# Two selective-scan passes on eight cores: eight buffers for pieces, products for gathered rows in steps 10 to 12, first searches apart, the bias added earlier and four banks for the last products

## The chip, the cores and the metric

One Trainium2 chip, all 8 of its cores, one launch. Each core runs the same program on its own inputs. The metric is the device time in microseconds of the slowest core, as the median of several executions. Nothing is exchanged between the cores.

## What is computed

The input x is 2 images of 256 channels and 64 x 64 = 4096 pixels. The reference, cut to what matters:

```python
x1 = x.reshape(B, C, H * W)
x1 = einsum('ij,bcj->bci', spiral_eye, x1).transpose(0, 2, 1)      # a permutation of the 4096 tokens
x2 = flip(x1, axis=1)                                              # the same tokens backwards
m1 = mamba(layernorm(x1), in_proj, conv_w, ..., out_proj)          # direction 1, own weights
m2 = mamba(layernorm(x2), ...)                                     # direction 2, own weights
out1 = einsum('ij,bcj->bci', despiral_eye, m1...)                  # another permutation
out2 = einsum('ij,bcj->bci', despiral_r_eye, m2...)                # a third one
out = conv_w @ concatenate([out1, out2]) + conv_b                  # 512 -> 256 channels

def mamba(u):
    x, z = split(u @ in_proj)                                      # 256 -> 2 x 512
    x = silu(causal convolution of x with 4 taps + conv_b)
    dt, Bs, Cs = split(x @ x_proj)                                 # 16, 16, 16
    delta = softplus(dt @ dt_w + dt_b)
    h = h * exp(delta * A) + (delta * x) * B                       # 512 channels x 16 states, 4096 steps
    y = (h * C summed over the 16 states) + x * D
    return (y * silu(z)) @ out_proj
```

The three "eye" inputs are 4096 x 4096 matrices of float32 that are permutations. The kernel may not take that for granted: it finds the place of the one in each row, gathers by it, and also counts the zeros of every row, so that it can fall back on dense products when a matrix is no permutation (it never does with these inputs).

## The kernel before

**Who does what.** Four cores share an image. Each runs both directions of the scan over all 4096 tokens, and finishes a quarter of the output pixels (1024 tokens, 8 tiles of 128). The tokens of a direction are cut into 8 chunks of T = 512, so there are 16 units (UNITS; 0 to 7 are direction 1, 8 to 15 direction 2). A unit has 16 steps (STEPS_PER_UNIT): half of the 512 channels (2 blocks of 128) by 2 of the 16 states in each, so 4 blocks of 128 x 512 numbers a step. A step is numbered g = 16 n + s.

**A step, engine by engine.**
- SyncE (`sync_program`) issues the load of the rows of B for step g (`load_b`, L658, 512 KB written: two rows of `bc_scr` copied to 128 partitions, two buffers) and of C for step g-1 (`load_c`, L667, four buffers), then pieces of the eye matrices (`load_piece`, L596) and stores. All of these go through one queue, in program order, and SyncE waits in that order too.
- GpSimd (POOL, `gpsimd_program`) multiplies u = delta * x by B into one of RING = 5 buffers `hb` (L1267, 128 x 2048), after `pool.wait_ge(summed, g - RING + 1)`: the buffer is free when TensorE has summed step g-5. Then it multiplies by C one or two blocks of step g-3 (`times_c`, L1198). Twice a unit it makes u (L1207). It also issues the indirect gathers (L1216, L1225, L1239, L1244, L1302) and multiplies gathered rows by silu(z) (`gate`, L1231).
- ScalarE (ACT, `scalar_program`) makes exp(delta * A) of each block in a PSUM bank (L1132), copies the last state out (L999, L1006), and takes every product of TensorE out of the PSUM banks (`take`). It works strictly in the order of the program.
- VectorE (DVE, `vector_program`) runs the scan of each block (L1334), multiplies by C the blocks that POOL doesn't (L1340), and in steps 9 and 14 finishes delta of the next unit (`step_sizes`, L1313).
- TensorE (PE, `tensor_program`) sums over the states: each block of step g-3 is transposed and added in PSUM (`sum_block`, L809). A unit also has the products of the next unit: x0 to x3 (L775) in steps 0 and 1, the convolution c0 to c3 (L785) in 2 to 5, proj (L791) in 7, d0 and d1 (L796) in 8, d2 and d3 in 13. Twice a unit x * D is added (`skips`, L823, in steps 3 and 11).

**The products' two banks.** All products other than the sums share the two banks of `g_ps` in turn, in the order of the list `plan.products`. In `make`, a product waits until ACT has taken the product two places before it; where that was a "d", it waits for more:

```python
            if at >= 2:

                pe.wait_ge(taken, at - 1)
                was, m = plan.products[at - 2]
                if was[0] == "d":
                    pe.wait_ge(delta_ready, KI * m + int(was[1]) + 1)
```

`delta_ready` is raised by `step_sizes` on DVE. `MAKE = (2, 0, 9, 0)` says that a step's first two products stand ahead of its sums on PE, and the others behind two blocks of them; `GRAB = (0, 0, 1, 9)` says at which of its four blocks ACT takes them.

**The searches.** Tile i of 128 rows of an eye matrix is 4 pieces of 512 KB. The product ("f", i) (`make`, L727) multiplies them with the numbers of the places. Tiles 0 to 7 are found in the prologue; `find_steps` gives the step of each other one (FIND_AT): spiral tiles 8 to 11 in steps 1, 3, 5, 7 of unit 0, then one in every four steps up to unit 5; then the 16 despiral tiles in steps 7 and 15 of units 6 to 13. Two steps behind a search POOL gathers its rows, three behind DVE takes their moments, four behind ACT normalises them, and ("n", i) (L733) turns them in step 12 (TURN_AT). ACT counts the zeros of each piece (`count`, L976). `STREAM` is the order of the pieces, those that are searched and those read again only to be counted; they go through EYE_RING = 6 buffers, and `reload_steps` sets the step at which SyncE loads piece j: RELOAD = 3 steps behind the use of piece j - EYE_RING. Four products w0 to w3 (L742) of each direction fold conv_w into out_proj, in steps 11 and 12 of unit 0.

**The products for gathered rows.** For each output tile e the kernel gathers the normalised rows (`gather_z`, Z_ROWS_AT, L1216), turns them ("a", L748), makes z ("z", L753), gathers the rows of y (`gather_y`, Y_ROWS_AT, L1225), gates them (`gate`, GATE_AT), turns them ("y", L757), and multiplies by the folded out_proj ("o", L761) into `got`. For direction 1 this is spread over units 7 to 15, one tile a unit; `after_scan_products` gives the steps (POST_AT): y in 12, o and a in 14, z in 15.

**The end.** Behind the last step ACT takes the sums, SyncE stores them to `y_scr`, POOL gathers the rows of direction 2 (L1302, 8 tiles) and then adds the bias to `got` (L1306, 128 x 2048); DVE gates the 8 tiles (L1395); PE turns each (L853) and multiplies it (L864) into one of two banks of `y_ps`; DVE adds `got` (L1400); SyncE stores. The third and later products wait for the add two before (`if e >= 2: pe.wait_ge(out_ready, e - 1)`), and DVE has all its gates ahead of its adds.

## Time and profile before

| | before |
|---|---|
| runs | 1994.24, 1996.18, 2000.38 us; median 1996.18 us |
| profiled execution | 1998.4 us; span of its slowest core (core 7) 1996.6 us, spans of all cores 1975.7 to 1996.6 us |
| mean granted TensorE clock | 0.794 to 0.805 on the eight cores |
| busy, core 7 | POOL 1732.6 us (87%), DVE 1715.2 (86%), ACT 1447.8 (73%), PE 1366.6 (68%) |
| DMA | 463.22 MB, mean 232 GB/s |
| chain that ended last | POOL 35%, DMA 20%, issue 17%, PE 15%, DVE 7%, ACT 5% |

The program counts its time from the first to the last instruction of a core (the span); the execution's own time is 1.8 us longer than the span of its slowest core. In the span, core 7 spends 115.5 us before the first L1267 of POOL (the prologue), 1829.6 us in the 256 steps up to the end of the last one (115.5 to 1945.1), and 51.5 us behind it. Unit n begins with POOL's L1267 of step 16 n. By these starts, units 0 to 15 of core 7 begin at 115.5, 237.1, 346.5, 458.8, 573.7, 685.5, 799.6, 913.8, 1028.1, 1145.6, 1264.1, 1378.3, 1493.3, 1609.0, 1723.2 and 1835.5 us.

In the rows further down, "idle before <- X" names what released an engine that waited; "issue" is a wait for which the profile shows no releaser.

### The profile page before, as it was taken

Reading aid. Unit: us, or ns where it says so; the run is one execution under the profiler, and the core shown is the slowest. Engines: PE = TensorE matmul, PEld = TensorE weight load, DVE = VectorE, ACT = ScalarE, POOL = GpSimd, SP = SyncE. Lnnn points to the kernel's source line nnn. Section 1 sums busy time; section 2 is a strip of 40 time slices with the busy share of each in tenths; the row PEclk is TensorE's granted clock in tenths of the full one; section 3 lists DMA queues with packets and bytes.
Section 4 is the critical chain, followed back from the end, with each engine's and each line's share of the span. In section 5 each row is a group of like instructions: output and inputs, shape, how many; then the busy total and the mean of one; then the engine's idle time right before and its main releaser. Section 6 shows DMA issues by size and latency. Waiting matters only on the chain.

```text
span 1996.6 us, 25042 instructions; the slowest of 8 cores (1975.7 to 1996.6 us)
## 1 busy us (share of the span) xinstructions
PE 1366.6 (68%) x7554; PEld 938.9 (47%) x7554; DVE 1715.2 (86%) x1891; ACT 1447.8 (73%) x3194; POOL 1732.6 (87%) x671
## 2 busy tenths in 40 slices
PE   1766686868677786758576576867757686776665
PEld 1334555545444554435354454545444454445444
DVE  0068899999989999889898998989899998999993
ACT  3467777877868787778777786777778777786752
POOL 0078899999999999999899898899989989999993
PEclk9968896879778786978778697878868787787787
DMA  9769788998989889788888887787878888787552
GB/s 261 246 180 279 213 252 254 256 241 240 257 251 254 236 247 246 223 245 245 232 247 239 224 237 224 232 252 229 243 244 237 224 223 268 220 244 225 172 161 78
DMA packets 149888, 463.22 MB, mean 232 GB/s; under 512 B 19920, under 2 KB 41680, under 8 KB 149744
## 3 DMA queue, kind: packets, MB, share of 16 engines
q1 hardware_dynamic: 141072, 444.59, 77.4%
q0 software_dynamic: 5120, 10.52, 1.7%
q10 hardware_dynamic: 3552, 6.42, 0.9%
q8 instruction: 62, 1.02, 0.2%
q14 instruction: 82, 0.67, 0.1%
HBM read 434.20 MB, written 27.26 MB: 231 GB/s over the span
## 4 chain that ended last, share of the span: by engine, by line
POOL 35%; DMA 20%; issue 17%; PE 15%; DVE 7%; ACT 5%; SPq 1%; POOLq 0%; ACTq 0%; DVEq 0%
POOL arena L1267 22%; DMA arena<-bc_scr 14%; POOL arena L1198 8%; PE y_ps L809 5%; DMA arena<-despiral_dram 4%; DVE da_ps L1334 4%; PE g_ps L791 4%; POOL arena L1207 2%; DVE arena L1340 2%; PE g_ps L796 2%; DMA arena<-spiral_dram 2%; PE g_ps L761 1%; ACT da_ps L1132 1%; DVE arena L1334 1%; PE g_ps L775 1%
## 5 line engine op out<-in xcount | busy, mean ns | idle before, releaser
L1267 POOL TENSOR_TENSOR arena<-arena 128x2048 f32<-128x2048 f32 x256 | 1160.6, 4534 | 107.9 <-PE y_ps L809 73.7
L1334 DVE TENSOR_TENSOR_SCAN da_ps<-da_ps,arena 128x512 f32<-128x512 f32 x708 | 881.6, 1276 | 100.6 <-ACT da_ps L1132 85.9
L809 PE MATMUL y_ps<-arena 128*128 128x128 f32 x4096 | 597.1, 306 | 285.2 <-POOL arena L1198 284.8
L809 PEld LDWEIGHTS y_ps<-arena 128*128 128x128 f32 x4096 | 536.0, 159 | 400.8 <-POOL arena L1198 309.1
L1132 ACT ACTIVATE da_ps<-arena 128x512 f32<-128x512 f32 x1024 | 684.3, 684 | 17.5 <-ACT arena L914 0.5
L1340 DVE TENSOR_TENSOR arena<-da_ps,arena 128x512 f32<-128x512 f32 x708 | 455.2, 673 | 10.2 <-DMA arena<-bc_scr 10.2
L1334 DVE TENSOR_TENSOR_SCAN arena<-da_ps,arena 128x512 f32<-128x512 f32 x316 | 394.9, 1264 | 30.4 <-ACT da_ps L1132 30.3
L1198 POOL TENSOR_TENSOR arena<-arena 128x512 f32<-128x512 f32 (+1 forms) x256 | 390.1, 1524 | 3.1 <-ACT arena L999 3.1
L785 PE MATMUL g_ps<-arena 128*128 128x512 f32 x512 | 239.1, 612 | 4.6 <-ACT arena L924 4.5
L999 ACT ACTIVATE arena<-da_ps 128x2 f32<-128x2 f32 (+1 forms) x452 | 74.9, 166 | 190.7 <-DVE arena L1340 182.6
L976 ACT ACTIVATE arena<-arena 128x1024 f32<-128x1024 f32 x192 | 200.5, 1044 | 0.1
L727 PE MATMUL g_ps<-arena 128*128 128x2 bf16 x1536 | 52.9, 165 | 135.3 <-DMA arena<-despiral_dram 64.0
L785 PEld LDWEIGHTS g_ps<-arena 128*128 128x128 f32 x512 | 95.0, 195 | 105.3 <-issue 98.9
L775 PE MATMUL g_ps<-arena 128*128 128x512 f32 x256 | 131.5, 662 | 11.3 <-ACT arena L924 9.4
L1239 POOL DMA_INDIRECT arena<-x_tok_dram,rows x32 | 31.4, 980 | 104.0 <-ACT arena L905 100.5
L727 PEld LDWEIGHTS g_ps<-arena 128*128 128x128 bf16 x1536 | 50.5, 103 | 148.7 <-DMA arena<-despiral_dram 65.3
L823 PE MATMUL y_ps<-arena 128*128 128x128 f32 x512 | 91.6, 353 | 28.4 <-ACT arena L1020 28.4
L823 PEld LDWEIGHTS y_ps<-arena 128*128 128x128 f32 x512 | 86.8, 262 | 37.2 <-issue 37.0
L796 PE MATMUL g_ps<-arena 16*128 16x512 f32 x128 | 94.5, 875 | 10.6 <-ACT arena L941 7.0
L1006 ACT ACTIVATE arena<-arena 128x1 f32<-128x1 f32 (+1 forms) x256 | 49.1, 192 | 62.7 <-DVE arena L1334 62.7
L791 PE MATMUL g_ps<-arena 128*48 128x512 f32 x128 | 92.2, 887 | 0.0
L775 PEld LDWEIGHTS g_ps<-arena 128*128 128x128 f32 x256 | 52.6, 216 | 70.8 <-issue 55.5
(94 smaller groups left out, 1079.7 us busy)
## 6 DMA issues: line engine op xcount, KB each, us to landing
arena<-bc_scr SPq DMA_DIRECT2D x512, 512.0 KB, 6.6
arena<-spiral_dram SPq DMA_DIRECT2D x216, 512.0 KB, 16.6
arena<-despiral_dram SPq DMA_DIRECT2D x64, 512.0 KB
y_scr<-arena SPq DMA_DIRECT2D x32, 512.0 KB
xt_scr<-arena ACTq DMA_DIRECT2D x8, 512.0 KB, 8.5
xn_scr<-arena SPq DMA_DIRECT2D x32, 128.0 KB, 9.7
arena<-xt_scr SPq DMA_DIRECT2D x8, 512.0 KB
arena<-in_proj_dram SPq DMA_DIRECT2D x2, 512.0 KB, 15.5
```

The source lines that it names most:

```text
L775: m = nc.tensor.matmul(bank, lay.w_in[:, k, col:col + P], moving, start=(k == 0), stop=(k == KD - 1))
L785: m = nc.tensor.matmul(bank, lay.conv_diag[:, j, a], x_pre[:, j, a:a + T], start=(a == 0), stop=(a == TAPS - 1))
L791: m = nc.tensor.matmul(bank[0:W + DTR], lay.w_proj[:, k], xs[n % 2][:, k], start=(k == 0), stop=(k == KI - 1))
L796: m = nc.tensor.matmul(bank, lay.w_dt[W:W + DTR, j * P:(j + 1) * P], proj[W:W + DTR], start=True, stop=True)
L809: m = nc.tensor.matmul(sums_at(q, b % KH), hb[g % RING][:, b, q * P:(q + 1) * P], ident, is_transpose=True, start=False, stop=last, skip_g ...
L823: m = nc.tensor.matmul(sums_at(q, k), xs[n % 2][:, at, q * P:(q + 1) * P], lay.skip_diag[n // NCH][:, at], start=(k == 0 and q % 2 == 0), ...
L976: nc.scalar.activation(piece, piece, ACT.Exp, scale=-3e38, accum_out=lay.zeros[:, p.cell:p.cell + 1]).then_inc(counted, 1)
L1132: nc.scalar.activation(da_ps[:, b], delta(n, k), ACT.Exp, scale=a_neg[n // NCH][:, k, st:st + 1]).then_inc(da_ready, 1)
L1198: nc.gpsimd.tensor_tensor(h, h, c_bc[g % C_RING][:, T:].unsqueeze(1).to_broadcast([P, BLOCKS - first, T]), ALU.mult).then_inc(hc_pool, 1)
L1267: nc.gpsimd.tensor_tensor(hb[g % RING].rearrange("p (s k) t -> p s k t", s=2), both, rows_b, ALU.mult).then_inc(bu_ready, 1)
L1334: nc.vector.tensor_tensor_scan(h, da_ps[:, b], hb[g % RING][:, b], where[:, st, k:k + 1], ALU.mult, ALU.add).then_inc(scanned, 1)
L1340: nc.vector.tensor_tensor(hb[g % RING][:, b], da_ps[:, b], c_bc[g % C_RING][:, b // 2 * T:(b // 2 + 1) * T], ALU.mult).then_inc(hc_vector, 1)
```

## The change

1. `EYE_RING` is 8 instead of 6: eight buffers for pieces. EARLY_RING stays 16 (8 + 8 instead of 6 + 10), so the prologue has as many as before. The reload of piece j now stands three steps behind the use of piece j - 8.
2. The first searches in the units are further apart: tiles 8 to 13 in steps 1, 4, 7, 10, 12 and 16 instead of 1, 3, 5, 7, 11 and 15. The turns of tiles 8 to 11 move from step 12 to step 15 of unit 0.
3. The products for gathered rows move: a from 14 to 10, y from 12 to 11, o from 14 to 12, z from 15 to 12. The gather for z moves from 11 to 8, the gate from 11 to 10; the gather of y stays in 8.
4. The bias is loaded in the prologue, into an area of its own, and POOL adds it to `got` before it waits for the last store of sums, not behind the eight gathers.
5. The last products take four banks (two of `y_ps`, two of `g_ps`), and wait for the add four before.

```diff
-EYE_RING = 6
+EYE_RING = 8
 EARLY_TILES = 8
-EARLY_RING = EYE_RING + 10
+BUSY_TILES = EARLY_TILES + 4
+EARLY_RING = EYE_RING + 8
...
-    at = {EARLY_TILES: 1, EARLY_TILES + 1: 3, EARLY_TILES + 2: 5, EARLY_TILES + 3: 7}
-    for i in range(EARLY_TILES + 4, NT):
+    at = {EARLY_TILES + k: step for k, step in enumerate((1, 4, 7, 10, 12, 16))}
+    for i in range(EARLY_TILES + 6, NT):
...
-TURN_AT = {i: (i // TC - 2) * STEPS_PER_UNIT + 12 for i in range(EARLY_TILES, NT)}
+TURN_AT = {i: (i // TC - 2) * STEPS_PER_UNIT + (15 if i < BUSY_TILES else 12) for i in range(EARLY_TILES, NT)}
...
     for e in range(NTO):
-        at.setdefault((NCH - 1 + e) * STEPS_PER_UNIT + 14, []).append(("a", e))
-        at.setdefault((NCH - 1 + e) * STEPS_PER_UNIT + 15, []).append(("z", e))
-        at.setdefault((NCH + e) * STEPS_PER_UNIT + 12, []).append(("y", e))
-        at.setdefault((NCH + e) * STEPS_PER_UNIT + 14, []).insert(0, ("o", e))
+        at.setdefault((NCH - 1 + e) * STEPS_PER_UNIT + 10, []).append(("a", e))
+        at.setdefault((NCH - 1 + e) * STEPS_PER_UNIT + 12, []).append(("z", e))
+        at.setdefault((NCH + e) * STEPS_PER_UNIT + 11, []).append(("y", e))
+        at.setdefault((NCH + e) * STEPS_PER_UNIT + 12, []).insert(0, ("o", e))
...
-Z_ROWS_AT = {(NCH - 1 + e) * STEPS_PER_UNIT + 11 if e < NTO else LAST * STEPS_PER_UNIT + SECOND_FROM + e - NTO - 1: e
+Z_ROWS_AT = {(NCH - 1 + e) * STEPS_PER_UNIT + 8 if e < NTO else LAST * STEPS_PER_UNIT + SECOND_FROM + e - NTO - 1: e
              for e in range(OUTS)}
-GATE_AT = {(NCH + e) * STEPS_PER_UNIT + 11: e for e in range(NTO)}
+GATE_AT = {(NCH + e) * STEPS_PER_UNIT + 10: e for e in range(NTO)}
...
+    def last_bank(i):
+
+        return (g_ps if i % 4 >= 2 else y_ps)[:, i % 2, 0:DIM]
...
+            sp.dma_start(lay.bias, t["bias"].to_broadcast([P, DIM])).then_inc(bias_ld, 16)
...
-            sp.wait_ge(summed, UNITS * STEPS_PER_UNIT)
-            sp.dma_start(lay.bias, t["bias"].to_broadcast([P, DIM])).then_inc(bias_ld, 16)
...
+            pe.wait_ge(y_out, 2 * HALVES * UNITS)
+            pe.wait_ge(taken, len(plan.products))
...
-                    if e >= 2:
-                        pe.wait_ge(out_ready, e - 1)
-                    else:
-
-                        pe.wait_ge(y_out, 2 * HALVES * UNITS)
+                    if e >= 4:
+                        pe.wait_ge(out_ready, e - 3)
...
         if not again:
+            pool.wait_ge(bias_ld, 16)
+            pool.wait_ge(taken, took("o", NTO - 1))
+            nc.gpsimd.tensor_tensor(lay.got, lay.got, lay.bias.unsqueeze(1).to_broadcast([P, NTO, DIM]), ALU.add
+                                    ).then_inc(biased, 1)
             pool.wait_ge(y_st, 16 * HALVES * UNITS)
```

The order on TensorE in steps 9 to 16 of a unit between 8 and 13, before. The line numbers are those of the kernel before: L809 are sums (16 rows a step), L823 the skips, L757 y, L796 d2 and d3, L761 o, L748 a, L727 the search of step 15, L753 z.

```order
L809 MATMUL y_ps<-arena 128x128 x48
L823 MATMUL y_ps<-arena 128x128 x8
L809 MATMUL y_ps<-arena 128x128 x16
L757 MATMUL g_ps<-arena 128x128 x4
L809 MATMUL y_ps<-arena 128x128 x16
L796 MATMUL g_ps<-arena 128x512 x2
L809 MATMUL y_ps<-arena 128x128 x16
L761 MATMUL g_ps<-arena 128x256 x4
L748 MATMUL g_ps<-arena 128x128 x2
L809 MATMUL y_ps<-arena 128x128 x16
L727 MATMUL g_ps<-arena 128x2 x32
L753 MATMUL g_ps<-arena 128x512 x2
```

Now (every line number of this part is one higher than before: L810 sums, L749 a, L758 y, L824 skips, L762 o, L754 z, L797 d2 and d3, L728 the search):

```order
L810 MATMUL y_ps<-arena 128x128 x32
L749 MATMUL g_ps<-arena 128x128 x2
L810 MATMUL y_ps<-arena 128x128 x16
L758 MATMUL g_ps<-arena 128x128 x4
L824 MATMUL y_ps<-arena 128x128 x8
L810 MATMUL y_ps<-arena 128x128 x16
L762 MATMUL g_ps<-arena 128x256 x4
L754 MATMUL g_ps<-arena 128x512 x2
L810 MATMUL y_ps<-arena 128x128 x16
L797 MATMUL g_ps<-arena 128x512 x2
L810 MATMUL y_ps<-arena 128x128 x32
L728 MATMUL g_ps<-arena 128x2 x32
```

All four products for gathered rows now stand ahead of d2 and d3; o stood as the first product behind them.

The order on POOL at the end, before (L1198 the last multiplications by C, L1302 the gathers, L1306 the bias):

```order
L1198 TENSOR_TENSOR arena<-arena 128x1024
L1198 TENSOR_TENSOR arena<-arena 128x512 x2
L1302 DMA arena<-y_scr,rows 128x512 x8
L1306 TENSOR_TENSOR arena<-arena 128x2048
```

and now:

```order
L1199 TENSOR_TENSOR arena<-arena 128x1024
L1199 TENSOR_TENSOR arena<-arena 128x512 x2
L1302 TENSOR_TENSOR arena<-arena 128x2048
L1307 DMA arena<-y_scr,rows 128x512 x8
```

The bias is added ahead of the gathers.

The steps at which SyncE loads the four pieces of a despiral tile that is searched in step F of TensorE are, by `reload_steps`, F-2, F-1, F and F+1 before, and F-4, F-3, F-2 and F-1 now. Of spiral tiles 9 to 11 the late pieces were loaded one step behind the search's own step; tile 9 is now loaded in the prologue, the pieces of tiles 10 and 11 three steps ahead.

## Rows read from the trace of the kernel before

**Rows 1.** The span of the core shown: us, mean granted clock.

```profile
core 7: 1996.6 us, clock 0.800
```

**Rows 2.** The page, core 7: busy us (share of the span) and instructions.

```profile
PE 1366.6 (68%) x7554; PEld 938.9 (47%) x7554; DVE 1715.2 (86%) x1891; ACT 1447.8 (73%) x3194; POOL 1732.6 (87%) x671
```

**Rows 3.** Stretches (units 1, 3, 10): length; PE, PEld, DVE, ACT, POOL busy; clock, DMA, GB/s.

```profile
237.10:346.50 109.40, 81.81 (x480) 57.85 (x477) 106.74 (x121) 87.48 (x203) 107.41 (x44) 0.80 0.90 256
458.80:573.70 114.90, 84.53 (x491) 60.14 (x490) 108.25 (x124) 88.00 (x203) 107.50 (x42) 0.78 0.91 243
1264.10:1378.30 114.20, 80.48 (x440) 54.49 (x437) 104.00 (x111) 86.49 (x185) 105.84 (x39) 0.81 0.79 238
```

**Rows 4.** POOL's waits, units 6 to 15: us in total, times, longest.

```profile
POOL arena L1267 <- PE y_ps L809: 62.1, 17, 6.5
POOL arena L1267 <- issue: 17.5, 11, 5.5
```

**Rows 5.** Timeline of unit 10, POOL: steps 0 and 9.

```profile
1264.07 4.56 POOL L1267 TENSOR_TENSOR arena<-arena 128x2048 f32<-128x2048 f32 x1 [5.56 <-PE y_ps L809]
...
1327.20 4.55 POOL L1267 TENSOR_TENSOR arena<-arena 128x2048 f32<-128x2048 f32 x1 [3.65 <-PE y_ps L809]
```

**Rows 6.** Timeline of unit 10, PE: the search in step 7 and proj.

```profile
1318.18 0.38 PE L727 MATMUL g_ps<-arena 128*128 128x2 bf16 x8 [5.46 <-DMA arena<-despiral_dram]
1318.49 6.63 PE L791 MATMUL g_ps<-arena 128*48 128x512 f32 x8
```

**Rows 7.** Timeline of unit 9, step 14: all engines around the product o.

```profile
1256.09 1.40 DVE L1313 SCALAR_TENSOR_TENSOR arena<-g_ps,arena 128x512 f32<-128x512 f32 x2
...
1256.93 3.75 PE L761 MATMUL g_ps<-arena 128*128 128x256 f32 x8 [6.21 <-issue]
...
1261.72 1.28 DVE L1334 TENSOR_TENSOR_SCAN arena<-da_ps,arena 128x512 f32<-128x512 f32 x1 [3.04 <-ACT da_ps L1132]
```

**Rows 8.** POOL's waits, units 1 to 5.

```profile
POOL arena L1267 <- issue: 12.5, 7, 3.0
```

**Rows 9.** Timeline of core 5, unit 14: SyncE in steps 7 and 8, then POOL.

```profile
1743.16 0.44 SPq L609 DMA_DIRECT2D y_scr<-arena  x1
1746.83 0.32 SPq L658 DMA_DIRECT2D arena<-bc_scr  x1
...
1756.43 4.51 POOL L1267 TENSOR_TENSOR arena<-arena 128x2048 f32<-128x2048 f32 x1 [2.68 <-issue]
```

**Rows 10.** Timeline of PE: skips (unit 0), d2 and d3, sums, z (unit 9).

```profile
143.49 3.66 PE L823 MATMUL y_ps<-arena 128*128 128x128 f32 x16
...
1243.33 3.78 PE L796 MATMUL g_ps<-arena 16*128 16x512 f32 x4
...
1247.04 3.67 PE L809 MATMUL y_ps<-arena 128*128 128x128 f32 x16
...
1264.54 1.96 PE L753 MATMUL g_ps<-arena 128*128 128x512 f32 x4
```

**Rows 11.** POOL's waits, unit 0.

```profile
POOL arena L1267 <- PE y_ps L809: 10.8, 3, 5.7
```

**Rows 12.** Timeline of the end: PE's products, the bias on POOL, DVE's gates and last add.

```profile
1969.81 4.53 POOL L1306 TENSOR_TENSOR arena<-arena 128x2048 f32<-128x2048 f32 x1
...
1970.17 5.93 DVE L1395 TENSOR_TENSOR arena<-arena 128x512 f32<-128x512 f32 x3 [0.48 <-DMA arena<-y_scr,rows]
...
1976.58 3.61 PE L864 MATMUL y_ps<-arena 128*128 128x256 f32 x8 [3.80 <-DVE arena L1400]
...
1982.64 1.90 PE L864 MATMUL y_ps<-arena 128*128 128x256 f32 x8
...
1984.81 1.90 PE L864 MATMUL y_ps<-arena 128*128 128x256 f32 x8
...
1990.64 0.43 DVE L1400 TENSOR_TENSOR arena<-y_ps,arena 128x256 f32<-128x256 f32 x1 [1.30 <-PE y_ps L864]
```

**Rows 13.** The gathers of y, L1225: time from issue to landing.

```profile
DMA to landing us min/median/max: 4.7/7.9/9.1
```

More of the change, by code:

```diff
@@ L266, in __init__ @@
         self.z_first = c.take(DIN)
+        self.bias = c.take(DIM)
         late = c.take(NTO * DIM + 2 * DIN)
@@ L297, in __init__ @@
         self.last_turned = e.take(NTO * DIN).rearrange("p (i k n) -> p i k n", i=NTO, k=KI)
-        self.bias = e.take(DIM)
         self.out_sb = self.x_in_words.rearrange("p (i n) -> p i n", i=NTO)
@@ L690, in sync_program @@
         load_c(UNITS * STEPS_PER_UNIT - 1)
-        if not again:
-            sp.wait_ge(summed, UNITS * STEPS_PER_UNIT)
-            sp.dma_start(lay.bias, t["bias"].to_broadcast([P, DIM])).then_inc(bias_ld, 16)
         store_y(LAST, 1)
@@ L1303, in gpsimd_program @@
                                         bass.IndirectOffsetOnAxis(ap=rows[:, at:at + 1], axis=0)).then_inc(rows_got[i % X_RING], 16)
-            pool.wait_ge(bias_ld, 16)
-            pool.wait_ge(taken, took("o", NTO - 1))
-            nc.gpsimd.tensor_tensor(lay.got, lay.got, lay.bias.unsqueeze(1).to_broadcast([P, NTO, DIM]), ALU.add
-                                    ).then_inc(biased, 1)
     def vector_program(dve):
@@ L1399, in vector_program @@
                 dve.wait_ge(last_product, i + 1)
-                nc.vector.tensor_tensor(lay.out_sb[:, i], y_ps[:, i % 2, 0:DIM], lay.got[:, i], ALU.add).then_inc(out_ready, 1)
+                nc.vector.tensor_tensor(lay.out_sb[:, i], last_bank(i), lay.got[:, i], ALU.add).then_inc(out_ready, 1)
     return {"sync": sync_program, "tensor": tensor_program, "scalar": scalar_program, "gpsimd": gpsimd_program,
```

3 lines of the change are left out of this document (1 added, 2 removed).

## The prediction

> **What bounds the kernel now.** I read the spans of the cores first: core 7 ends last, at 1996.6 us, with a clock like all others [rows 1]. The busy times say little: POOL 87%, DVE 86% [rows 2]. By stretch they say more. Unit 1 lasts 109.40 us and POOL is busy for 107.41 of it: there POOL bounds, with 2.0 us of small gaps, and DVE with 106.74 us is right behind. Unit 10 lasts 114.2 us with only 105.84 us of POOL and 104.00 of DVE: some 8 us of it are stalls in which both stand [rows 3]. POOL's waits name them: in units 6 to 15 L1267 waits 62.1 us for PE's sums, in 17 places, and 17.5 us for something the profile doesn't show [rows 4]. In the timeline these are two places a unit, at the start of step 9 (3.65 us in unit 10) and of the next unit's step 0 (5.56 us) [rows 5]. POOL's step g needs the sums of step g-5, which PE does in its step g-2: the places to look at are PE's steps 7 and 14.
>
> In step 7 PE waits for a piece of the despiral matrix, 5.46 us in unit 10, then does proj, and the sums come behind both [rows 6]. Eight units (6 to 13) have that search; on core 7 the stalls at step 9 add up to 28.9 us. In step 14 the product o stands 6.21 us with no releaser named: it starts 0.84 us after DVE's L1313 begins [rows 7]. That is the rule of the banks: two places before o stands d2, so o waits for DVE's `step_sizes` of step 14, with the sums of step 11 behind it. ACT takes o ahead of its next exp, so DVE waits 3.04 us for ACT too. The eight stalls at step 0 of units 8 to 15 (unit 7 has only a, and its stall is the shortest) add up to 32.7 us.
>
> **Part 1, eight buffers.** Despiral pieces are issued two steps earlier. SyncE's step g is released when POOL has ended hb of step g-2, so the last piece of a search now starts some 14 us sooner than before, where PE waited 5.46 us for it: the wait goes, and up to 28.9 us with it. Nothing is loaded more often, and as many pieces fall in each step of units 1 to 13. Two more pieces are loaded in the prologue, behind the fifth search, together with the bias; I cost them at nothing, since SyncE has issued all of that before the first rows of B are needed; without that cover it is two transfers, about 4 us at 256 GB/s.
>
> **Part 2, products in steps 10 to 12.** In the order y now follows a, and o follows y; two places before o is a, before z is y, before y is d1. None waits for step 14. Product a still has d0 two places before it, and in PE's step 10 waits for `step_sizes` of DVE's step 9. In unit 9 PE was ready for step 14 at 1250.7 (1256.93 - 6.21), and DVE ended the sizes of its step 14 at 1257.5 [rows 7]; one step of DVE earlier, 6.5 us, is 1251.0, so this wait costs a at most 0.3 us, and I count nothing. The stall goes: up to 32.7 us. What PE has in steps 11 to 13 grows: y 0.9 (4 of the 16 turns that sums are), skips 3.66, sums 3.67; o 3.75, z 1.96, sums 3.67; d2 and d3 3.78, sums 3.67, all at the slower rows [rows 7, 10]: 25.1 us against three steps of 6.9. PE may end step 13 as late as POOL's step 15 begins, four steps or 27.5 us after it starts step 11, so 2.4 us are left, and nothing is lost. POOL's step 8 gains one gather and step 10 the gate, step 11 loses both: nothing in the sum of a unit. On POOL's own queue the gather of z now stands right ahead of the gather of y. The gate follows two steps behind that gather, 12 us or more, and it lands after 7.9 us, at most 9.1 [rows 13].
>
> **What takes its place.** Without stalls a unit of 8 to 14 costs what POOL does, 105.9, and the gaps of unit 1, 2.0: 107.9 us. But unit 3 had no such product and lasted 114.9 us [rows 3]; in units 1 to 5 POOL waits 12.5 us for "issue" [rows 8], 2.5 a unit. Core 5 shows what that is: the load of B for step 8, issued at 1746.83 behind a store of y, isn't used until 1756.43, with a POOL stall of 2.68 us [rows 9]. It is a late row of B, in the units where the DMA share is 0.90. These waits are partly hidden behind the stalls now, and the faster pace brings them out: upper end 110.4 us a unit on a slow core. I take 110, near the upper end, because core 7 and the others that end last showed this in units 2 to 5. So units 7 to 14 cost 8 x 110 = 880 us and unit 15 its 109.6 less 4.2 and plus 1, 106.4: together 986 against 1031.3 (913.8 to 1945.1), less 45. Unit 6 loses its stall at step 9, 2.3. Together 47 of the 62.1 us.
>
> A rule of the Trainium skill speaks to this term ("DMA: Bandwidth & Descriptors", Specifications): 16 DMA engines at about 27 GiB/s each, 435 GB/s in all. By it the 256 GB/s of unit 1 leave much room, no row of B would be late, and 47 would be 64 (the waits for "issue" would go as well). The trace shows a share of 0.90 at 256 GB/s, and late rows, so I follow the trace.
>
> **Part 3, first searches.** Unit 0 has 10.8 us of stalls for the sums, nearly all at steps 9 and 14 [rows 11]. The first is the search in step 7, whose pieces were issued behind their own step; now they are three steps ahead: less 4.6. The second is steps 11 and 12, with one search, eight w and four n among them; one search and the turns leave: of 5.7 I take 4 off. The turns now stand in step 15, right ahead of x0 of unit 2, which needs the last of them: up to 3 us of new stall in unit 1, I take 1.5. With about 1 us of late pieces at steps 3 and 5: less 8, between 3 and 11.
>
> **Part 4, the end.** Now DVE's last three gates take 5.93 us, since POOL adds the bias next to them; before that a gate took 0.7. PE's third product waits 3.80 us for the first add behind them, and then takes 3.61 us instead of 1.90 [rows 12]. Moved up, the bias (4.53 us) lies where POOL waits for the store of sums. With four banks the third product begins at 1972.8 (1976.58 - 3.80), the fifth, two times 2.17 later (1982.64 to 1984.81), at 1977.1, and the last add 8.0 us behind that as now, at 1985.1 instead of 1990.64. Less 5.5, between 4 and 7. The gates end by 1974, so they hold nothing.
>
> **The sum** against the profiled execution: 1998.4 - 47 - 8 - 5.5 = 1937.9. It was 2.2 us above the median of the runs: 1936.
>
> **Rivals.**
> - *Rows of B come out later still.* Units 2 to 5 took 113.3 us on core 7; less the 1.6 us that POOL has less to do in unit 10 than in unit 3: 111.7 [rows 3]. Eight units times 1.7: 1950. For it: the share of 0.90. Against: unit 10 has 0.79 with as many pieces. 0.17.
> - *No row is late.* 107.9 a unit, 17 us less: 1919. For it: unit 1. Against: units 3 and 5. 0.17.
> - *The pile on PE in steps 11 to 13 is too high.* If it is 3 us over its 2.4 us of slack, POOL stalls 3 us at step 14 or 15 in eight units: 1960. For it: PE's slow rows are at half the clock of the quick ones. Against: PE is busy 80 of 114 us. 0.14.
> - *The buffers don't do what they say*: SyncE, which waits in order, reaches the reload no earlier, because it waits for the count of piece j-8. Then most of 28.9 us stays, about 24: 1960. Against: the counts stand where they stood. 0.06.
> - *Slower: POOL stops at the gate.* The gather of y, behind that of z in the same queue, lands later than step 10 begins to wait for it. POOL is the bound, so each us counts, eight times. It decides from 12.5 us of landing; with 62 us to lose it is slower from 20.3 us, and at 22 it is 2010. Against: 9.1 at most [rows 13]. 0.04.
>
> **The numbers.** About 0.3%, 6 us, is what a measurement can tell from no change. My forecast has 0.40. The 0.02 left is for a mixture that ends within 6 us. Faster: 0.40 + 0.17 + 0.17 + 0.14 + 0.06 = 0.94; same 0.02; slower 0.04. Range: from 1916, the case without late rows with 3 us more off unit 0, to 1966, the pile or the buffers with 6 us less off unit 0 and the end.
>
> **What would show it.** POOL's waits for L810 in units 6 to 15 at under 15 us, none above 1 us at steps 9 and 0; PE's search in step 7 with no wait for despiral pieces; "issue" in POOL's waits up from 17.5 us to 20 or more; units 8 to 13 at 109 to 111 us; the last add some 40 us behind the end of the last L1268, where it was 45.5. Wrong would be: stalls at steps 14 or 15 (the pile), a gap ahead of the gate on POOL, units at 112 or more, or DVE's waits for ACT around step 12 as long as they were in step 14.

## The result: 1927 us, and where the 70 us came from

| | before | after |
|---|---|---|
| median of the runs, same chip | 1996.89 us | 1927.04 us |
| range of the runs | 1994.24 to 2000.38 | 1924.83 to 1930.21 |
| profiled execution: time, span | 1998.4, 1996.6 (core 7) | 1928.66, 1926.8 (core 5) |

The ratio is 0.965, with a 95% interval of 0.9628 to 0.9672: 70 us less. The forecast was 1936, in a range of 1916 to 1966. The line numbers of PE, POOL and DVE in the kernel after are one higher than before (L1268 is hb, L810 the sums), but for the bias, which is L1302 now. In some runs one die had a lower clock than the other and ended later, so one comparison far below is also made on the four cores of the other die.

Spans and busy times of after, slowest core and page:

```profile
core 5: 1926.8 us, clock 0.826
PE 1389.0 (72%) x7554; PEld 956.7 (50%) x7554; DVE 1708.4 (89%) x1891; ACT 1454.5 (75%) x3194; POOL 1733.8 (90%) x671
```

The instructions and POOL's busy time are those of before [rows 2]; what went is idle time. Stretches of after: units 1, 3 and 10, and from the end of the last hb to the end of the program (columns as in [rows 3]):

```profile
230.20:342.80 112.60, 85.68 (x527) 61.77 (x528) 106.26 (x120) 89.95 (x207) 107.52 (x43) 0.78 0.93 256
455.90:567.40 111.50, 81.12 (x493) 56.37 (x492) 107.92 (x124) 88.65 (x204) 107.44 (x42) 0.83 0.88 249
1229.10:1340.00 110.90, 86.97 (x445) 60.27 (x444) 106.83 (x115) 89.02 (x191) 105.97 (x40) 0.82 0.83 245
1881.50:1926.80 45.30, 28.19 (x148) 24.72 (x148) 17.31 (x26) 13.85 (x21) 19.32 (x14) 0.83 0.27 83
```

Unit 10 was 114.2 us with the same 105.8 of POOL [rows 3]. POOL's waits in units 6 to 15, all that is left of L1268 there:

```profile
POOL arena L1268 <- issue: 22.3, 17, 2.6
```

The 62.1 us for PE's sums [rows 4] are gone, to the last one. In units 1 to 5 the waits with no releaser are 15.7 us (one of 2.1 us, ahead of the first hb of unit 6, is in both counts), in unit 0 4.6 us with another 1.4 us put down to B's own load:

```profile
POOL arena L1268 <- issue: 15.7, 13, 2.6
```

```profile
POOL arena L1268 <- issue: 4.6, 3, 3.2
POOL arena L1268 <- DMA arena<-bc_scr: 1.4, 1, 1.4
```

TensorE in unit 10 of after, steps 7 and 10 to 15 (start, us, line, count, and idle time before with what ended it):

```profile
1275.52 0.94 PE L728 MATMUL g_ps<-arena 128*128 128x2 bf16 x32
1276.39 5.33 PE L792 MATMUL g_ps<-arena 128*48 128x512 f32 x8
...
1301.47 0.66 PE L749 MATMUL g_ps<-arena 128*128 128x128 f32 x2 [3.01 <-issue]
...
1312.47 1.97 PE L762 MATMUL g_ps<-arena 128*128 128x256 f32 x8
1314.28 1.88 PE L754 MATMUL g_ps<-arena 128*128 128x512 f32 x4
...
1320.77 1.87 PE L810 MATMUL y_ps<-arena 128*128 128x128 f32 x8 [3.75 <-POOL arena L1199]
1322.57 3.78 PE L797 MATMUL g_ps<-arena 16*128 16x512 f32 x4
...
1336.19 1.06 PE L728 MATMUL g_ps<-arena 128*128 128x2 bf16 x32 [3.33 <-issue]
```

The search of step 7 runs in one piece, 32 products in 0.94 us, where the last 8 had waited 5.46 us [rows 6]. Product o has no wait, where it had stood 6.21 us [rows 7]. Products o and z are done early enough for PE to wait 3.75 us for POOL's products with C within step 13: PE has room there. Two waits remain on PE, for a bank in step 10 (product a, 3.01 us) and in step 15 (the search, 3.33 us). Neither holds anybody: POOL has no wait for the sums behind them in units 6 to 15.

What does hold POOL is this, in the same unit: SyncE's store of sums and load of B, then hb of step 8.

```profile
1270.87 0.43 SPq L613 DMA_DIRECT2D y_scr<-arena  x1
...
1273.77 0.32 SPq L663 DMA_DIRECT2D arena<-bc_scr  x1
...
1282.76 4.53 POOL L1268 TENSOR_TENSOR arena<-arena 128x2048 f32<-128x2048 f32 x1 [1.88 <-issue]
```

The load of B follows the store by 2.9 us, and hb of its step begins 9.0 us behind the issue, after a stall of 1.88 us: the pattern of [rows 9]. Over the whole program B's loads have this time from issue to landing:

```profile
DMA to landing us min/median/max: 3.4/6.2/12.4
```

The end of after: bias, first gather, last gate, adds and products.

```profile
1891.73 4.51 POOL L1302 TENSOR_TENSOR arena<-arena 128x2048 f32<-128x2048 f32 x1
1896.88 1.04 POOL L1307 DMA_INDIRECT arena<-y_scr,rows  x1 [0.64 <-DMA y_scr<-arena]
...
1911.06 0.69 DVE L1396 TENSOR_TENSOR arena<-arena 128x512 f32<-128x512 f32 x1 [1.65 <-DMA arena<-y_scr,rows]
1911.67 0.75 DVE L1401 TENSOR_TENSOR arena<-y_ps,arena 128x256 f32<-128x256 f32 x2
...
1912.77 1.90 PE L865 MATMUL y_ps<-arena 128*128 128x256 f32 x8
...
1920.78 0.43 DVE L1401 TENSOR_TENSOR arena<-g_ps,arena 128x256 f32<-128x256 f32 x1 [1.30 <-PE g_ps L865]
```

The bias lies almost wholly in the wait for the last store (0.64 us of that wait is left). The last gate takes 0.69 us, where three took 5.93 [rows 12], no product waits for an add, and the last add starts 39.3 us behind the end of the 256th hb (1881.5), where it was 45.5.

**The difference by stretch**, core 7 before against core 5 after (starts and ends of hb of step 0 of each unit, from the timelines):

| stretch | before | after | measured | the prediction's term |
|---|---|---|---|---|
| up to unit 0 | 115.5 | 115.7 | +0.2 | 0 |
| unit 0 | 121.6 | 114.5 | -7.1 | -8: -9.6 here and +1.5 in unit 1 |
| units 1 to 5 | 562.5 | 559.1 | -3.4 | 0 (the +1.5 is in the row above) |
| unit 6 | 114.2 | 113.7 | -0.5 | -2.3 |
| units 7 to 14 | 921.7 | 869.0 | -52.7 | -41.7 (880) |
| unit 15 | 109.6 | 109.5 | -0.1 | -3.2 (106.4) |
| behind the last hb | 51.4 | 45.3 | -6.1 | -5.5 |

### The profile page after: what moved, and what is told of

It is laid out like the page before. It is cut to its first block, busy times and chain, and to the rows that moved or that the text cites. A ratio compares the mean times of both kernels' runs of the same rounds, so it can differ in the third digit from the quotient of the medians.

```text
span 1926.8 us, 25032 instructions; the slowest of 8 cores (1903.1 to 1926.8 us)
## 1 busy us (share of the span) xinstructions
PE 1389.0 (72%) x7554; PEld 956.7 (50%) x7554; DVE 1708.4 (89%) x1891; ACT 1454.5 (75%) x3194; POOL 1733.8 (90%) x671
## 4 chain that ended last, share of the span: by engine, by line
POOL 44%; DMA 31%; issue 13%; DVE 4%; PE 4%; ACT 3%; SPq 1%; POOLq 0%; DVEq 0%; ACTq 0%
POOL arena L1268 31%; DMA arena<-bc_scr 29%; POOL arena L1199 8%; POOL arena L1208 2%; DVE da_ps L1335 2%; DVE arena L1341 1%; DMA arena<-spiral_dram 1%; SPq L588 1%; PE g_ps L786 1%; POOL arena L1245 1%; ACT da_ps L1133 1%; PE g_ps L792 1%; POOL arena L1217 1%; PE g_ps L776 1%; DMA arena<-x_tok_dram,rows 0%
## 5 line engine op out<-in xcount | busy, mean ns | idle before, releaser
L1268 POOL TENSOR_TENSOR arena<-arena 128x2048 f32<-128x2048 f32 x256 | 1160.3, 4533 | 43.4 <-issue 40.6
L1335 DVE TENSOR_TENSOR_SCAN da_ps<-da_ps,arena 128x512 f32<-128x512 f32 x708 | 882.5, 1280 | 64.4 <-ACT da_ps L1133 45.8
L810 PE MATMUL y_ps<-arena 128*128 128x128 f32 x4096 | 641.4, 320 | 251.6 <-POOL arena L1199 251.5
L810 PEld LDWEIGHTS y_ps<-arena 128*128 128x128 f32 x4096 | 572.6, 167 | 376.4 <-POOL arena L1199 281.2
L797 PE MATMUL g_ps<-arena 16*128 16x512 f32 x128 | 95.0, 879 | 31.0 <-ACT arena L942 27.5
L728 PE MATMUL g_ps<-arena 128*128 128x2 bf16 x1536 | 51.8, 166 | 78.1 <-issue 45.5
L728 PEld LDWEIGHTS g_ps<-arena 128*128 128x128 bf16 x1536 | 50.7, 106 | 90.4 <-issue 68.2
L824 PE MATMUL y_ps<-arena 128*128 128x128 f32 x512 | 80.8, 320 | 6.2 <-ACT arena L1021 6.0
L824 PEld LDWEIGHTS y_ps<-arena 128*128 128x128 f32 x512 | 76.1, 232 | 15.0 <-issue 11.5
```

The costliest lines, as they stand in the source:

```text
L728: m = nc.tensor.matmul(bank[:, 0:2], high, lay.places_bf[:, b], start=(b == 0), stop=(b == NT - 1))
L810: m = nc.tensor.matmul(sums_at(q, b % KH), hb[g % RING][:, b, q * P:(q + 1) * P], ident, is_transpose=True, start=False, stop=last, skip_g ...
L824: m = nc.tensor.matmul(sums_at(q, k), xs[n % 2][:, at, q * P:(q + 1) * P], lay.skip_diag[n // NCH][:, at], start=(k == 0 and q % 2 == 0), ...
L1268: nc.gpsimd.tensor_tensor(hb[g % RING].rearrange("p (s k) t -> p s k t", s=2), both, rows_b, ALU.mult).then_inc(bu_ready, 1)
L1335: nc.vector.tensor_tensor_scan(h, da_ps[:, b], hb[g % RING][:, b], where[:, st, k:k + 1], ALU.mult, ALU.add).then_inc(scanned, 1)
```

## The experiments

The theory: the stall at step 9 is the late despiral piece, that at step 0 the banks' rule on o, unit 0 and the end are apart from both, and what is left is late rows of B. Rivals: the buffers don't reach the reload, PE's pile in steps 11 to 13 sets the pace, or the rest is something other than B.

Twelve kernels ran in three groups, each on one chip with the kernel before beside it (medians of before: 1995.44, 2007.26 and 2003.92 us), so ratios are compared and not times; the change itself was measured apart from them, with before beside it (1996.89 us). The columns of stalls are worked out from the traces: gaps of over 0.3 us ahead of hb on POOL, mean of the eight cores, units 7 to 15, the stall ahead of step 0 apart from step 9 and the rest. "Unit" is the mean length of units 7 to 14. The ratio is of all runs, the other columns are of one profiled execution of each kernel.

| kernel | ratio (95%) | unit 0 | unit | tail | stalls, step 0 / 9 / all |
|---|---|---|---|---|---|
| before | 1 | 122.4 | 115.1 | 52.4 | 36.3 / 24.9 / 70.8 |
| after | 0.965 (0.9628 to 0.9672) | 114.7 | 108.2 | 45.8 | 3.3 / 0 / 14.7 |
| only_buffers | 0.9822 (0.9794 to 0.9849) | 117.7 | 111.8 | 52.9 | 35.0 / 0 / 44.1 |
| only_products | 0.9807 (0.978 to 0.9835) | 122.5 | 110.2 | 53.8 | 5.7 / 14.3 / 30.9 |
| only_searches | 0.9968 (0.9954 to 0.9982) | 115.3 | 115.2 | 53.6 | 36.7 / 25.3 / 71.3 |
| only_end | 0.9968 (0.9955 to 0.998) | 122.4 | 115.5 | 44.7 | 38.9 / 25.6 / 74.3 |
| only_y_and_o | 0.9892 (0.986 to 0.9924) | 122.7 | 113.4 | 54.7 | 16.4 / 23.6 / 56.5 |
| six_buffers | 0.9788 (0.9751 to 0.9824) | 117.7 | 111.0 | 45.9 | 5.3 / 16.4 / 37.6 |
| b_ring3 | 0.9841 (0.9805 to 0.9877) | 119.3 | 109.5 | 48.0 | 3.9 / 17.0 / 25.9 |
| y_by_act | 0.9584 (0.9558 to 0.961) | 116.0 | 108.0 | 47.0 | 1.5 / 0 / 13.0 |
| only_gather_z | 0.9978 (0.9955 to 1.0) | 122.7 | 114.7 | 53.0 | 38.1 / 17.1 / 67.5 |
| double_o | 0.9643 (0.9607 to 0.9679) | 114.9 | 108.6 | 46.4 | 3.3 / 0 / 16.9 |
| b_ahead | 0.9576 (0.9543 to 0.9609) | 113.7 | 106.6 | 45.8 | 0 / 0 / 1.4 |
| b_ahead_y_halves | 0.9492 (0.9465 to 0.9519) | 115.0 | 106.4 | 45.6 | 0 / 0 / 0.0 |

### Each part alone

**only_buffers**: before, with eight buffers for pieces.

```diff
-EYE_RING = 6
-EARLY_RING = EYE_RING + 10
+EYE_RING = 8
+EARLY_RING = EYE_RING + 8
```

> The kernel before with eight buffers for pieces instead of six, and nothing else. My theory (PE's search in step 7 holds up the sums that POOL waits for at step 9): the stalls at step 9 of units 6 to 13 go, 28.9 us on core 7; some us come back as late rows of B, so 22 to 29 us less than before, and the stalls at step 0 stay at about 33 us. If SyncE reaches the reload no earlier, the stalls at step 9 stay and the time falls by less than 6 us. If the two kinds of stall make up for each other (a unit that loses one waits longer at the other), under 15 us.

POOL in units 10 and 11, its stalls:

```profile
1233.88 4.56 POOL L1267 TENSOR_TENSOR arena<-arena 128x2048 f32<-128x2048 f32 x1 [5.57 <-PE y_ps L809]
...
1286.88 4.53 POOL L1267 TENSOR_TENSOR arena<-arena 128x2048 f32<-128x2048 f32 x1 [1.41 <-issue]
...
1347.02 4.57 POOL L1267 TENSOR_TENSOR arena<-arena 128x2048 f32<-128x2048 f32 x1 [5.09 <-PE y_ps L809]
```

Step 0 keeps its 5.6 and 5.1 us, and step 9 has no stall; the row between is step 8. So the pieces are what made step 9 late, and the buffers do reach the reload. The gain is 35.5 us (0.0178 of 1996), more than expected. Unit 0 gains 4.7 us of it, for there TensorE waited for pieces too (before, core 7, unit 0):

```profile
PE g_ps L727 <- DMA arena<-spiral_dram: 13.0, 5, 8.5
```

Units 1 to 6 are 5.8 us shorter on the mean core, units 1 to 5 alone 4.3 (550.2 instead of 554.5). In these five TensorE doesn't wait for a piece on any core before, and they also came out 2.9 and 2.6 us shorter in only_products and only_end, which leave them as they were. So most of this may not come from the buffers; what it comes from isn't shown.

**only_products**: before, with the products, the gather of z and the gate moved.

```diff
-        at.setdefault((NCH + e) * STEPS_PER_UNIT + 14, []).insert(0, ("o", e))
+        at.setdefault((NCH + e) * STEPS_PER_UNIT + 12, []).insert(0, ("o", e))
```

and so for a, y, z, the gather of z and the gate, as in the change.

> The kernel before with the products for gathered rows, their gather and their gate in the steps of the change, and nothing else. My theory (o waits in the order of the banks for VectorE's step_sizes of step 14, with the sums behind it): the stalls at step 0 of units 8 to 15 go, 32.7 us on core 7, and 25 to 33 us of the time with them; the stalls at step 9 stay at about 29 us. If the pile on PE in steps 11 to 13 is too high, stalls come up at steps 14 and 15 and the gain is under 15 us.

TensorE's search of step 7 in unit 10, and POOL's step 9 behind it:

```profile
1287.40 0.39 PE L727 MATMUL g_ps<-arena 128*128 128x2 bf16 x8 [1.20 <-DMA arena<-despiral_dram]
...
1295.36 0.39 PE L727 MATMUL g_ps<-arena 128*128 128x2 bf16 x8 [7.57 <-DMA arena<-despiral_dram]
```

```profile
1304.16 4.55 POOL L1267 TENSOR_TENSOR arena<-arena 128x2048 f32<-128x2048 f32 x1 [3.71 <-PE y_ps L809]
```

Step 0's stalls fall from 36.3 to 5.7 us. The gain is 38.5 us, above what was expected, since the stalls at step 9 fall as well, from 24.9 to 14.3 us, although PE waits longer for the pieces (7.57 us here). The gather of z stands ahead of that stall now, and so fills some of it; only_gather_z below takes that apart.

**only_searches** and **only_end**: before, with the first searches and turns moved, and with the bias and the four banks.

```diff
-    at = {EARLY_TILES: 1, EARLY_TILES + 1: 3, EARLY_TILES + 2: 5, EARLY_TILES + 3: 7}
-    for i in range(EARLY_TILES + 4, NT):
+    at = {EARLY_TILES + k: step for k, step in enumerate((1, 4, 7, 10, 12, 16))}
+    for i in range(EARLY_TILES + 6, NT):
```

> The kernel before with the first searches apart and the turns of tiles 8 to 11 in step 15 of unit 0, with six buffers. My theory: unit 0 loses most of its stalls at steps 9 and 14, 5 to 9 us of the time, and units 6 to 15 stay as they are. With six buffers the pieces come later than in the change, so the gain may be 2 us less. If the turns right ahead of x0 cost what they save, no change within 2 us.

```diff
-                    if e >= 2:
-                        pe.wait_ge(out_ready, e - 1)
+                    if e >= 4:
+                        pe.wait_ge(out_ready, e - 3)
```

> The kernel before with the bias loaded and added earlier and four banks for the last products. My theory: 4 to 7 us less, all of it behind the last step (51.5 us before, 46 now); the last three gates on VectorE take 0.7 us each instead of up to 4.7. If the last products are bound by the gathers instead, under 3 us.

Each gives 6.4 us (0.0032). only_end takes 7.7 from the tail. only_searches takes 7.1 us from unit 0 and brings a new wait for the sums into steps 1 and 2 of unit 1, 1.7 to 2.9 us on seven of the eight cores. Core 1, unit 1:

```profile
POOL arena L1267 <- PE y_ps L809: 2.6, 2, 1.5
```

That is the price of the turns ahead of x0 that the prediction put at 1.5.

**The parts don't add.** 35.5 + 38.5 + 6.4 + 6.4 = 87 us apart, 70 together. In units 7 to 14 the buffers give 3.4 us a unit and the products 4.9, together 6.9: 1.4 a unit or 11 us are counted twice. In unit 0 the buffers give 4.7 and the searches 7.1, together 7.7: another 4 us.

### What the parts share

**six_buffers**: the change with the ring of before.

```diff
-EYE_RING = 8
-EARLY_RING = EYE_RING + 8
+EYE_RING = 6
+EARLY_RING = EYE_RING + 10
```

> The change with six buffers for pieces again. Alone, eight buffers were worth 35 us and the products 38, together with the other parts 87 where the change gave 70. In the run with the products alone the stalls at step 9 were already 14.3 us instead of 24.9. So here I expect the stalls at step 9 at about 14 us on the mean core and a time 17 to 22 us above the change, 1945 to 1950. If the parts don't overlap there but in something else, it is 28 us or more above, and the stalls at step 9 are 25 us.

The stalls at step 9 come back with 16.4 us, not with 24.9, as expected. The time is 0.0138 or 28 us above the change, which is the other reading's figure and not the 17 to 22 expected: unit 0 costs 3 us more, and units 1 to 6 0.6 each. The two ratios come from two groups of runs, each with an interval of 0.002 to 0.004 to either side, so the time doesn't tell the readings apart; the stalls do.

**only_gather_z**: before, with the gather of z in step 8 instead of 11.

```diff
-Z_ROWS_AT = {(NCH - 1 + e) * STEPS_PER_UNIT + 11 if e < NTO else
+Z_ROWS_AT = {(NCH - 1 + e) * STEPS_PER_UNIT + 8 if e < NTO else
```

> The kernel before with the gather of rows for z in step 8 instead of 11, and nothing else. With all products moved the stalls at step 9 fell from 24.9 to 14.3 us in units 7 to 15, though TensorE waits for the pieces as long as before. My theory for that overlap: the gather (0.98 us and 0.27 of gap) is POOL work that now lies ahead of the stall at step 9 and is done while POOL would have waited. So here each stall at step 9 of units 7 to 13 falls by 1.25 us, 24.9 to about 16, the stalls at step 0 stay at 36, and the time falls by 4 to 9 us. If the overlap comes from the stall at step 0 itself (it sets how TensorE and POOL stand to each other), the stalls at step 9 stay at 25 us and the time within 3 us.

POOL in unit 10, its stalls in steps 7 and 9:

```profile
1307.92 4.51 POOL L1267 TENSOR_TENSOR arena<-arena 128x2048 f32<-128x2048 f32 x1 [2.93 <-issue]
...
1324.77 4.55 POOL L1267 TENSOR_TENSOR arena<-arena 128x2048 f32<-128x2048 f32 x1 [1.82 <-PE y_ps L809]
```

The stalls at step 9 lose 7.8 us a core of 24.9, and a gather is 0.98 us of POOL with 0.27 of gap, times seven 8.8: work moved ahead of a stall is free. That is the share of the products' gain that vanishes once the buffers have removed the stall. The time shows 4.4 us of it, with an interval that just reaches 1.

**only_y_and_o**: before, with o, y and the gate moved, a and z left in steps 14 and 15.

```diff
-        at.setdefault((NCH + e) * STEPS_PER_UNIT + 12, []).append(("y", e))
-        at.setdefault((NCH + e) * STEPS_PER_UNIT + 14, []).insert(0, ("o", e))
+        at.setdefault((NCH + e) * STEPS_PER_UNIT + 11, []).append(("y", e))
+        at.setdefault((NCH + e) * STEPS_PER_UNIT + 12, []).insert(0, ("o", e))
```

> The kernel before with the gate in step 10, y in 11 and o in 12; a stays in step 14 and z in 15. It tells the wait of step 14 from the work in it. My theory (the order of the banks): a is now the first product behind d2 and d3 and inherits o's wait, so TensorE stands some 5 to 6 us ahead of each a (L748); the sums behind it come sooner only by o's own 3.75 us, so the stalls at step 0 fall from 36 to some 10 to 16 us in all, and the time by 18 to 28 us. If it is the amount of work in step 14 that holds up the sums, TensorE doesn't wait ahead of a, the stalls at step 0 are gone, and the time is that of the run with all products moved, about 1957 us.

TensorE's product a of unit 10, and step 0 of the next unit on POOL:

```profile
1358.80 0.66 PE L748 MATMUL g_ps<-arena 128*128 128x128 f32 x2 [7.59 <-issue]
```

```profile
1363.04 4.52 POOL L1267 TENSOR_TENSOR arena<-arena 128x2048 f32<-128x2048 f32 x1 [2.02 <-PE y_ps L809]
```

Now a stands two places behind d2, and a has the wait: 53.5 us in eight places over the program. The banks' rule is what held o; no other property of o was. The stalls at step 0 fall to 16.4, with 7.1 more at step 1, since a itself is short (0.66 us against 3.75).

**double_o**: the change with each product o of gathered rows done twice into the same bank.

```diff
-                for k in range(KI):
-                    m = nc.tensor.matmul(bank[:, 0:DIM], lay.y_turned[:, k], lay.w_out[0][:, k], start=(k == 0), stop=(k == KI - 1))
+                for _ in range(2):
+                    for k in range(KI):
+                        m = nc.tensor.matmul(bank[:, 0:DIM], lay.y_turned[:, k], lay.w_out[0][:, k], start=(k == 0), stop=(k == KI - 1))
```

> The change with the product o made twice in step 12 (the second time over the first, so the result is the same). It measures what room TensorE has there. By the sum of the prediction 2.4 us are left with all rows at their slow values, and a second o (2.0 to 3.75 us) makes 1.4 us too much at most: stalls at steps 14 and 15 of 0 to 1.4 us in eight units, 0 to 11 us of time. If TensorE has no room at all, 16 to 30 us. If the rows are mostly the quick ones, nothing within 3 us.

The ratio is 0.9643, the change has 0.965. PE has 64 matmuls more, and POOL has no wait for the sums in units 7 to 15 on any core, so the pile has room: the rival of a pile falls.

### What is left: late rows of B

**b_ring3**: three buffers for B, seven for pieces, and SyncE's whole queue a step earlier.

```diff
-EYE_RING = 8
-B_RING, C_RING = 2, 4
-RELOAD = 3
+EYE_RING = 7
+B_RING, C_RING = 3, 4
+RELOAD = 4
```

> The change with three buffers for rows of B instead of two, seven for pieces instead of eight (the memory), and RELOAD 4 so that pieces are issued at about the same time. What is left of POOL's stalls in the change has no releaser named (40.6 us on its slowest core). My theory: they are rows of B that land late, so a load issued a step sooner takes nearly all of them away: POOL's waits for issue fall from about 30 us on the mean core to under 8 us, and the time by 10 to 22 us against the change, to 1905 to 1917. If POOL was not waiting for B, nothing changes within 4 us. If VectorE is then the bound (104 to 107 us a unit), POOL waits for the sums instead and the gain is under 8 us.

POOL's and SyncE's waits in the whole program:

```profile
POOL arena L1268 <- PE y_ps L810: 43.7, 18, 6.4
POOL arena L1268 <- issue: 27.7, 21, 6.2
```

```profile
SPq L672 <- POOL arena L1199: 1341.3, 252, 11.6
```

This missed, and it was badly built. The stalls at step 8 fall from 6.5 to 1.6 us, but those at step 9 are back with 17.0: the pieces are late again, as with six buffers. SyncE's steps are now let go at L672, the load of C, for which four buffers are as many as before (1341.3 us of its waits; in the change it has 343.2 there and 1005.8 at the load of B), so the queue as a whole hardly came earlier. That reading wasn't tested by itself. The kernel moved several things at once, and shows only that the third buffer of B does something.

**y_by_act**: the change with the store of sums issued by ScalarE behind its own copy, not by SyncE ahead of the load of B.

```diff
-            if s == STORE_Y_LOW:
-                store_y(n, 0)
...
+            if i == 1:
+                act.wait_ge(y_out, 2 * (HALVES * n + half + 1))
+                act.dma_start(y_scr[n * T:(n + 1) * T, cols].rearrange("(q p) c -> p q c", p=P), y_tok).then_inc(y_st, 16)
```

> The change with the stores of sums to y_scr issued by ScalarE right behind its copies (steps 10 and 2) instead of by SyncE in steps 15 and 7. My theory: late rows of B at steps 8 and 0 are those that stand in SyncE's queue behind the store of y (512 KB in runs of 1 KB). If so, the stalls at steps 8 and 0 (6.5 and 3.3 us in units 7 to 15 on the mean core, 1.7 and 4.3 in units 1 to 6) go, 8 to 15 us less than the change. If it is the load on the DMA engines as a whole, they move to steps 11 and 3 and the time stays within 4 us.

The stalls are 13.0 us instead of 14.7, but in other places: at steps 0 and 8 they fall from 3.3 and 6.5 to 1.5 and 1.4, and steps 5 and 6 get 4.9 and 2.9. The lateness follows the store to where it is now. It isn't the order in SyncE's queue, at least not by itself. The landings say the same (issue to landing, medians of the loads of B in units 7 to 15 on all cores, where the trace has the landing, about four in ten): in steps 5, 6, 13 and 14 they take 7.7, 7.2, 7.9 and 8.6 us, where they took 5.4, 6.0, 5.6 and 5.3 in the change, and in steps 0 and 8 5.8 and 6.3 instead of 6.9 and 7.7. So a load of B takes longer near a store of sums.

The time fits neither reading: the ratio is 0.0066 or 13 us below the change, as expected if the stalls went, and the stalls stayed. The profiled execution was the slowest of the six (1932.91 us, the fastest took 1918.05), and the two ratios come from two groups of runs. Where these 13 us come from isn't shown.

**b_ahead**: only the load of B a step earlier, into a third buffer.

```diff
+        load_b(0)
         for g in range(UNITS * STEPS_PER_UNIT):
-            load_b(g)
+            if g + 1 < UNITS * STEPS_PER_UNIT:
+                load_b(g + 1)
```

with `EYE_RING = 7` and `B_RING, C_RING = 3, 4`.

> The change with three buffers for rows of B and seven for pieces, where SyncE issues the load of B for step g+1 at the place at which it issued that for step g; all else in its queue stays where it was (in b_ring3 the pieces came late, with 17.0 us of stalls at step 9). My theory: the late rows of B go, POOL's stalls fall from 5.7 + 9.1 + 14.7 us on the mean core (unit 0, units 1 to 6, 7 to 15) to about 10 in all, if seven buffers still bring the pieces in time; 10 to 18 us less than the change, a ratio of 0.956 to 0.960 to the kernel before. If DMA as a whole is short, the wait moves to rows of C or to pieces and the ratio is 0.963 to 0.967.

The stretch of unit 10 on its core 0:

```profile
1219.00:1325.70 106.70, 78.74 (x434) 55.44 (x434) 104.31 (x113) 88.34 (x187) 105.87 (x40) 0.85 0.95 253
```

and POOL's waits in units 6 to 15:

```profile
POOL arena L1270 <- PE y_ps L812: 4.4, 2, 2.9
```

Here the waits for "issue" ahead of hb are gone, 14.7 us of stalls are 1.4, and unit 10 has 0.83 us beside POOL's 105.87. What "issue" hid was B: its load alone was moved, and a buffer for pieces less can't take a stall away. The ratio is 0.9576, in the expected band.

In units 0 to 6 the stalls hardly fell, from 14.8 to 12.9 us on the mean core, and all stalls together are 14.3 us where about 10 were expected. They are now mostly waits for TensorE's sums: at steps 9, 10 and 14 of unit 0, steps 1 and 2 of unit 1 (the turns) and step 14 of unit 5. POOL on core 0, the whole program:

```profile
POOL arena L1270 <- PE y_ps L812: 20.0, 15, 4.0
POOL arena L1270 <- issue: 2.2, 1, 2.2
```

**b_ahead_y_halves**: b_ahead, with each store of sums cut into two of half the rows, two steps apart.

```diff
-            if s == STORE_Y_LOW:
-                store_y(n, 0)
+            if s in (STORE_Y_LOW - 2, STORE_Y_LOW):
+                store_y(n, 0, int(s == STORE_Y_LOW))
```

> b_ahead, and each store of y in two halves of 256 KB, two steps apart (13 and 15, 5 and 7). If the burst of the store is what makes rows late, the stalls that b_ahead leaves at steps 8 and 0 go, 2 to 6 us less than b_ahead. If three buffers for B already cover the burst, the same as b_ahead within 3 us.

Its page, and unit 10 on its core 0:

```profile
span 1900.8 us, 25064 instructions; the slowest of 8 cores (1895.6 to 1900.8 us)
...
PE 1358.8 (71%) x7554; PEld 941.3 (50%) x7554; DVE 1702.9 (90%) x1891; ACT 1452.1 (76%) x3194; POOL 1732.9 (91%) x671
```

```profile
1213.40:1320.20 106.80, 82.10 (x436) 57.58 (x437) 104.42 (x113) 88.44 (x187) 105.80 (x39) 0.82 0.91 253
```

This is the fastest version, 1903.18 us against 1917.57 for b_ahead, both on one chip: 5.1% below before, 1.6% below the change by the ratios. It beats both kernels. But the 14 us between the last two are more than the 2 to 6 expected, and more than the stalls hold (1.4 us). In four of b_ahead's six runs cores 4 to 7 ended last, at 1912.8 to 1925.6 us, with cores 0 to 3 at 1903.3 or less. In two of the four they had a clearly lower clock (0.77 to 0.79), in the other two 0.81 to 0.83. On cores 0 to 3 of those four the slowest is 1902.3 us in the median, and 1900.7 in the six runs of the halves. But the mean of all eight cores over all six runs is 1903.5 us for b_ahead and 1896.8 for the halves, and in the two profiled executions 1899.3 and 1898.1. So the halves are worth between 1 and 7 us of work, and a narrower spread of the cores: 5 to 13 us in the six runs instead of 18 to 32, and 19 to 26 in the change. Why b_ahead's cores spread more isn't settled.

## The prediction, point by point

**What bounds the kernel: right.** POOL's two stalls a unit, and both causes. The waits for the sums are gone in units 6 to 15 (under 15 us was said), and each cause was shown by a kernel with the other one left in.

**Part 1: right.** No wait for despiral pieces in step 7. Left out was that the buffers also help unit 0, where only_buffers gained 4.7 us; the searches take the same stalls, so the sum wasn't wrong by it.

**Part 2: right, but for a's wait.** Stalls at step 0 went, the pile had room (double_o; o and z take 1.97 and 1.88 us in unit 10, and o had been put at 3.75), and the gate has no wait. It was said that a would wait at most 0.3 us; it waits 3.01 us in unit 10. That costs nothing, since PE has the time.

**What takes its place: mis-sized.** This is the step that missed. The term was 110 us a unit for units 7 to 14, 880 in all, and they took 869.0 on core 5, 108.6 a unit. By core 5's timeline such a unit is 105.65 us of POOL, 0.74 of gaps of under 0.3 us and 2.24 of stalls for rows of B; the prediction had 105.9, 2.0 and 2.1. So late rows were sized right for a core that ends last. What was too dear is the 2.0 us of gaps, carried over from unit 1 as floor: 10 of the 11 us. The kernel before shows that they don't carry over: on its core 7 the gaps of under 0.3 us are 1.76 us a unit in units 1 to 5 and 0.64 in units 7 to 14. Without a stall, units 7 to 14 of b_ahead_y_halves are 106.4.

In the other direction, unit 15 was to lose 4.2 us for its stall at step 0. That stall stands ahead of the unit's first hb, so it lies in unit 14 by the way the stretches were cut, and was taken off twice: 109.5 us, not 106.4. Together units 7 to 15 gave 52.8 us instead of 45, and unit 6 gave 0.5 instead of 2.3. Units 1 to 5 were put at nothing and gave 3.4 us on these two cores, 2.0 on the mean core, and no run shows what for. That the time came out only 9 us below the forecast is in part luck, since the double count and unit 6 made up for 5 of the 11 us.

By the rule of the Trainium skill ("DMA: Bandwidth & Descriptors", Specifications) no row would have been late, and the time 1919. The trace doesn't agree: 22.3 us of POOL's waits on core 5 in units 6 to 15 are late rows, at 245 GB/s in unit 10, and in b_ahead they went when the load was moved. The result lies midway between that 1919 and the forecast, but not because fewer rows were late.

**Part 3: right in its sum, not in its parts.** Less 8 was said, -7.1 measured on the slowest core, -7.7 on the mean core. All 10.8 us of waits for the sums went from unit 0 [rows 11], where 9.6 of late pieces and sums had been taken off, but waits for rows of B there are 6.1 us on core 5, where core 7 had 2.7 before. The new stall in unit 1, put at 1.5 us, isn't there on core 5 and is 0.6 to 2.0 us on three other cores. It is real all the same: only_searches has it on seven cores and b_ahead on all eight, with 1.5 to 3.3 us. So in the change it seems to be covered by POOL's waits for rows of B, which b_ahead took away.

**Part 4: right.** Less 5.5 was said, 6.1 measured; the last add stands 39.3 us behind the 256th hb, about 40 was said.

**Rivals.** Rows later still (1950): refuted, units 7 to 14 took 108.6. The pile (1960): refuted by double_o. The buffers without effect (1960): refuted by only_buffers. The gate: no stall ahead of it. No row late (1919): rows were late, as much as allowed, though the time lies 8 us from this rival's and 9 from the forecast. The signs said beforehand: "issue" waits of 20 or more (22.3), units 8 to 13 at 109 to 111 (107.9 to 110.8, three of the six below 109), no stall at steps 14 or 15.

## What to carry to other kernels

Two stalls in a unit have two causes, and one wait removed leaves the other; find each through the distance of its ring (POOL's step g needs PE's step g - 2), and test it by moving the wait's owner, as with a in place of o. The gains of parts measured alone don't add where the work of one fills the stall that another removes. When the waits that a trace names are gone, look at the ones it calls "issue": here they were a load issued one step too late, cheap to move and worth more than 10 us.
